# Threading the feed-forward part of six layers into one attention pipeline

**Profiler page.** How to read it: one execution, slowest core, us unless ns; L and a number is a source line. 1 busy time by engine, 2 the same in 40 slices (tenths; PEclk the granted TensorE clock), 3 DMA queues, 4 the chain that set the end, 5 groups by cost and what they waited for, 6 DMA issues and landing times. The chain is left out here.

```text
span 3400.6 us, 173512 instructions
## 1 busy us (share of the span) xinstructions
PE 3093.2 (91%) x70608; PEld 2351.1 (69%) x70608; DVE 2746.3 (81%) x5562; ACT 2513.6 (74%) x8465; POOL 2168.7 (64%) x2156
## 2 busy tenths in 40 slices
PE   6699998989999889999889999898999988999986
PEld 4477776667777657777657777656777765777763
DVE  4589996689998479999478999668999847999946
ACT  3488887378888358888548888737888836888842
POOL 1477775667776467777466777467777656777643
PEclk9799999999999999999899999999999999999987
DMA  2022221022222112222102222102222211222200
GB/s 69 10 58 63 57 60 52 27 56 64 56 60 61 37 38 65 56 60 60 56 17 62 60 57 63 48 27 64 56 62 58 58 35 46 56 62 58 59 26 25
DMA packets 109804, 175.40 MB, mean 52 GB/s; under 512 B 26160, under 2 KB 32432, under 8 KB 108848
## 3 DMA queue, kind: packets, MB, share of 16 engines
q1 hardware_dynamic: 109616, 172.88, 18.7%
HBM read 19.69 MB, written 2.10 MB: 6 GB/s over the span
## 5 line engine op out<-in xcount | busy, mean ns | idle before, releaser
L437 POOL TENSOR_TENSOR rt<-rt,tmp 128x512 f32<-128x512 f32 x768 | 971.5, 1286 | 181.4 <-DVE tmp L1035 181.3
L443 POOL TENSOR_TENSOR rt<-rt,rn 128x512 f32<-128x512 f32 x768 | 777.1, 1043 | 342.0 <-DVE rn L1065 309.5
L858 ACT ACTIVATE pr<-ps,mx 128x64 f32<-128x64 f32 x3072 | 927.5, 371 | 4.7 <-DVE mx L1071 4.3
L858 ACT ACTIVATION_READ_ACCUMULATOR pr<-ps,mx 128x1 f32 x3072 | 795.0, 266 | 0.0
L1034 DVE TENSOR_TENSOR rt<-pu,tab 128x512 f32<-128x512 f32 x768 | 526.5, 686 | 108.6 <-ACT sq L849 89.9
L600 PE MATMUL pu<-w_hi,x_lo 128*128 128x512 f32 x1152 | 534.6, 464 | 55.2 <-DVE tmp L1035 33.8
L849 ACT ACTIVATE sq<-pu 128x512 f32<-128x512 f32 x768 | 448.7, 626 | 162.3 <-PE pu L602 143.5
L1035 DVE TENSOR_TENSOR tmp<-pu,tab 128x512 f32<-128x512 f32 x768 | 522.4, 680 | 0.0
L1042 DVE TENSOR_REDUCE ss<-sq 128x16 f32<-128x1024 f32 x384 | 465.8, 1213 | 5.2
L602 PE MATMUL pu<-w_hi,x_hi 128*128 128x512 f32 x1152 | 466.1, 405 | 0.2 <-issue 0.2
L601 PE MATMUL pu<-w_lo,x_hi 128*128 128x512 f32 x1152 | 462.8, 402 | 0.0
(11 more groups left out here) (150 smaller groups left out, 5893.8 us busy)
## 6 DMA issues: line engine op xcount, KB each, us to landing
vw<-v SPq DMA_DIRECT2D x768, 64.0 KB, 2.0
vw<-v SPq DMA_DIRECT2D x384, 128.0 KB, 2.4
vwx<-v SPq DMA_DIRECT2D x384, 128.0 KB, 2.4
w_in<-wqkv SPq DMA_DIRECT2D x6, 1536.0 KB, 6.1
wo_s<-wo SPq DMA_DIRECT2D x6, 512.0 KB, 7.0
out<-x SPq DMA_DIRECT2D x8, 256.0 KB, 2.3
w_s<-w SPq DMA_DIRECT2D x6, 341.0 KB, 3.1
w_s<-w SPq DMA_DIRECT2D x6, 192.0 KB, 2.9
```

The costliest lines, as they stand in the source:

```text
L437: pool.tensor_tensor(r, r, tmp[:, c, :], ALU.add).then_inc(rope_done, 1)
L443: pool.tensor_tensor(r, r, per_head(rn[:, j % 2, c, :]), ALU.mult).then_inc(norm_done, 1)
L858: e = act.activation(pr[:, j % 2, c, par, :], ps[:, par, c * SLOTS:(c + 1) * SLOTS], ACT.Exp, bias=mx[:, j % 2, par, c:c + 1], accum_out=r ...
```

**Old kernel.**

| quantity | value |
|---|---|
| time, median of 3 runs | 3407.84 us (3404.86 to 3408.29) |
| time of the profiled execution | 3402.39 us |
| span of the profile | 3400.6 us |
| TensorE matmuls (PE), busy | 3093.2 us, 91% |
| TensorE weight loads (PEld), busy | 2351.1 us, 69% |
| VectorE (DVE), busy | 2746.3 us, 81% |
| ScalarE (ACT), busy | 2513.6 us, 74% |
| GpSimd (POOL), busy | 2168.7 us, 64% |
| mean granted clock of TensorE | 0.966 |

**Computes.**

```python
def attn_layer(x, Wqkv, qs, ksc, Wo):
    q, k, v = split(x @ Wqkv)               # 16 heads of 64
    q = rotary(l2norm(q) * qs); k = rotary(l2norm(k) * ksc)
    return local_attention(q, k, v) @ Wo    # each window of 32 sees itself and the one before
def ffn_layer(x, g, bln, W1, b1, W2, b2):
    xn = (x - mu) / jnp.sqrt(var + 1e-05) * g + bln
    a, gate = jnp.split(xn @ W1 + b1, 2, -1)             # 341 columns each
    return a * jax.nn.gelu(gate, approximate=False) @ W2 + b2
for i in range(6):
    x = attn_layer(shift_tokens(x), Wqkv[i], q_scale[i], k_scale[i], Wo[i]) + x
    x = ffn_layer(shift_tokens(x), ln_g[i], ln_b[i], W1[i], b1[i], W2[i], b2[i]) + x
```

**Change tried.** The layers become one pipeline of attention steps, 192 tiles long, filled and drained once. The feed-forward part works on half a sequence (256 columns) and is cut into pieces that stand inside the attention steps: an even step has `down`, `spread_rstd` and `mean`, an odd step `up` and `variance`, three to five half sequences behind attention. It gets SBUF buffers of its own, and shares PSUM banks with the turning of keys (`pt`) and with the applied probabilities (`px`). The next layer's weights are loaded in thirds ahead of time, and are rounded and split in place, in the last step of a layer and the first ones of the next. The first layer's are split during the first attention block.

```diff
+        def sequence_steps(step, g, role):
+            for j in range(NT):
+                step("loop", j, g, [True] * 3, role)
+
+        def pipeline(eng, step, finish, swaps):
+
+
+
+
+
+            for g in range(3):
+                for j in range(NT):
+                    step("first" if g == 0 else "loop", j, g, parts(g * 2 + j // 2), None)
+            if swaps:
+                with eng.Fori(3, B - 1) as g:
+                    sequence_steps(step, g, None)
+                sequence_steps(step, B - 1, "last")
+                with eng.Fori(1, DEPTH) as l:
+                    sequence_steps(step, l * B, "first")
+                    sequence_steps(step, l * B + 1, "second")
+                    with eng.Fori(2, B - 1) as b:
+                        sequence_steps(step, l * B + b, None)
+                    sequence_steps(step, l * B + (B - 1), "last")
             else:
-                feed(n + B + 1, 1, False, False, False, True, B + 1)
-
-        def layers(eng, attend, *steps):
-
-            attend("first", 0, 0, 0, 0, 0)
-            with eng.Fori(0, DEPTH - 1) as l:
-                layer_steps(eng, l, True, attend, *steps)
-            layer_steps(eng, DEPTH - 1, False, attend, *steps)
+                with eng.Fori(3, DEPTH * B) as g:
+                    sequence_steps(step, g, None)
+            for j in range(NT):
+                step("drain", j, DEPTH * B, parts(DEPTH * B * 2 + j // 2), None)
+            for i in range(2, 5):
+                finish(DEPTH * B + i // 2, i % 2, parts(DEPTH * B * 2 + i))
 
         def first_steps(eng, step):
 
...
+            def load_ahead(l):
+
+                sp.wait_ge(lo_split, l * 3)
+                apart(sp)
+                load_weights(l, 0)
+                load_weights(l, 1)
+                sp.wait_ge(tab_ready, l * 4)
+                apart(sp)
+                load_scales(l)
+                sp.wait_ge(w1_split, l)
+                apart(sp)
+                load_up(l)
...
+            def split_weights(l, c):
+
+                at = slice(c * INNER, (c + 1) * INNER)
+                pool.wait_ge(w_high, l * 3 + c + 1)
+                apart(pool)
+                pool.tensor_tensor(w_lo[:, at], w_in[:, c % 2, :], w_hi[:, at].bitcast(F32), ALU.subtract).then_inc(lo_split, 1)
+
...
+            def ffn_step(even, f, centre, norm):
+
+                if even:
+                    if norm:
+                        shift(f - 1)
+                    if centre:
+                        square_centred(f)
+                elif centre:
+                    diagonals(f)
...
+            def attention_step(part, j, g, fed, role):
+
+                t = g * NT + j
+                has = live(part, j)
+                f = g * 2 + j // 2 - 3
+                if has[0]:
+                    for c in range(2):
                         pool.wait_ge(u_read, t * QC + c + 1)
-                        pool.tensor_tensor(r, r, tmp[:, c, :], ALU.add).then_inc(rope_done, 1)
-                    split_x(1 - j % 2, t + 1, l, next_tile(j, b))
+                        pool.tensor_tensor(rt[:, j % 2, c, :], rt[:, j % 2, c, :], tmp[:, c, :], ALU.add).then_inc(rope_done, 1)
+                l = g >> 3
+                if role == "last" and j == 3:
+                    split_weights(l + 1, 0)
+                    tables(l + 1, 0)
+                if role == "first" and j == 1:
+                    split_weights(l, 2)
+                if role == "second" and j == 3:
+                    split_up(l)
+                ffn_step(j % 2 == 0, f, fed[0], fed[1])
+                if has[0]:
+                    for c in range(2, QC):
+                        pool.wait_ge(u_read, t * QC + c + 1)
+                        pool.tensor_tensor(rt[:, j % 2, c, :], rt[:, j % 2, c, :], tmp[:, c, :], ALU.add).then_inc(rope_done, 1)
+                if role == "last" and j == 3:
+                    split_weights(l + 1, 1)
+                    tables(l + 1, 1)
+                if has[0]:
+                    split_x(1 - j % 2, t + 1, sequence(g + (j + 1) // NT, 0) + (j + 1) % NT * P)
                     pool.wait_ge(newton, (t + 1) * NEWTON)
                     for c in range(QC):
                         r = heads8(rt[:, j % 2, c, :])
                         pool.wait_ge(rope_done, t * QC + c + 1)
                         pool.tensor_tensor(r, r, per_head(rn[:, j % 2, c, :]), ALU.mult).then_inc(norm_done, 1)
 
...
+            def turn(j, t, part, cs, up_read):
 
                 if cs[0] == 2:
                     pe.wait_ge(qk_evac, t * 2 + 1)
+                elif up_read is not None:
+                    pe.wait_ge(h_done, up_read)
                 elif part != "first":
                     pe.wait_ge(ot_evac, t - 2)
                 pe.wait_ge(norm_done, t * QC + cs[-1] + 1)
@@ -642,11 +741,13 @@
...
+            def up(f):
+
+                pe.wait_ge(xn_split, f + 1)
+                for c in range(FC):
+                    m = FROWS[c]
+                    to = (pt[0:m, 0, :], pt[0:m, 1, :], px[0:m, 1, :])[c]
+                    for half in range(2):
+                        first = half * FF + c * P
+                        w_h, w_l = w1_hi[:, first:first + m], w1_lo[:, first:first + m]
+                        dst = to[:, half * PART:(half + 1) * PART]
+                        nc.tensor.matmul(dst, w_l, xn_hi[:, :], start=True, stop=False)
+                        nc.tensor.matmul(dst, w_h, xn_lo[:, :], start=False, stop=False)
+                        mm = nc.tensor.matmul(dst, w_h, xn_hi[:, :], start=False, stop=True)
+                    mm.then_inc(mm1_done, 1)
+
+            def down(f):
+
+                pe.wait_ge(h_done, f * FC + FC)
+                for c in range(FC):
+                    mm = nc.tensor.matmul(px[:, 1, PART:2 * PART], w2_s[0:FROWS[c], c, :], hh[0:FROWS[c], c, :],
+                                          start=(c == 0), stop=(c == FC - 1))
+                mm.then_inc(mm2_done, 1)
+
+            def spread_rstd(f):
+
+                pe.wait_ge(diag_done, f * 2 + 2)
+                nc.tensor.matmul(px[:, 1, 0:PART], ones[:, :], diag_lo[:, :], start=True, stop=False)
+                nc.tensor.matmul(px[:, 1, 0:PART], ones[:, :], diag_hi[:, :], start=False, stop=True).then_inc(rb_done, 1)
+
+            def mean(pos):
+                nc.tensor.matmul(px[:, 0, P:P + PART], mean_w[:, :], xs_all[:, bass.ds(pos, PART)], start=True, stop=True)\
+                    .then_inc(mean_done, 1)
+
+            def variance(f):
+
+                pe.wait_ge(lsq_done, f + 1)
+                for k in range(2):
+                    mm = nc.tensor.matmul(px[:, 0, P + k:P + k + 1], lsq[:, k * P:(k + 1) * P], mean_w[:, 0:1], start=True, stop=True)
+                mm.then_inc(lvar_done, 1)
+
+            def ffn_step(even, f, pos, t, has, fed):
+
+                centre, norm, feed = fed
+                if (norm or feed or centre) and has[3]:
+                    pe.wait_ge(pt_evac, t - 2)
+                if even:
+                    if feed:
+                        down(f - 2)
+                    if norm:
+                        spread_rstd(f - 1)
+                    if centre:
+                        if t is None:
+                            pe.wait_ge(resid_done, f * 4 + 4)
+                        mean(pos)
+                else:
+                    if norm:
+                        if has[4]:
+                            pe.wait_ge(ot_evac, t - 3)
+                        up(f - 1)
+                    if centre:
+                        variance(f)
...
+                even = j % 2 == 0
+                up_read = None if even or not fed[1] else f * FC - 1
+                after = None if not fed[0] else (xc_done, f + 1) if even else (lvar_read, f + 1)
+                ffn_step(even, f, pos, t, has, fed)
                 if has[4]:
                     project_output(at[4], t - 4, has[3])
...
                 if has[1]:
-                    turn(at[1], t - 1, part, (0, 1))
+                    turn(at[1], t - 1, part, (0, 1), up_read)
                 if has[0] and not early:
                     project(j, t, part, (2, 3))
                 if has[3]:
-                    apply(at[3], t - 3, pair, has[4], LOW)
...
+            def round_weights(l, c):
+
+                at = slice(c * INNER, (c + 1) * INNER)
+                act.wait_ge(w_load[c % 2], l * 16 + 16 if c == 1 else l * 32 + (32 if c == 2 else 16))
+                apart(act)
+                act.activation(w_hi[:, at], w_in[:, c % 2, :], ACT.Copy).then_inc(w_high, 1)
+
...
+            def gate(f, c):
+
+                m = FROWS[c]
+                act.wait_ge(mm1_done, f * FC + c + 1)
+                apart(act)
+                to = (pt[0:m, 0, :], pt[0:m, 1, :], px[0:m, 1, :])[c]
+                act.activation(gl[0:m, c, :], to[:, PART:2 * PART], ACT.Gelu, bias=b1_s[0:m, FC + c:FC + c + 1])\
+                    .then_inc(gelu_done, 1)
+
+            def round_normed(f):
+
```

(294 more changed lines are left out.)

321 lines of the change are left out of this document (107 added, 214 removed).

**Predicted.** The prediction took TensorE to bound both joined stretches. From 3408 us it took 275 (seams) and 10 (start), added 115 (half columns), 25 (splitting) and 30 (handoffs): 3293 us, forecast as 3300 us, range 3220 to 3385.

**After the run.** Run time went up by 9.7%.

The changed kernel takes 3734.24 us (median of 4 runs, 3729.49 to 3739.01) against 3406.35 us (4 runs): a ratio of 1.0965, 95% interval 1.0946 to 1.0985, some 328 us more. The forecast was a faster kernel, 3300 us (range 3220 to 3385).

What follows compares the result with a forecast made beforehand.

Steps and rivals of the forecast that it cites:

- ScalarE's loads hide: Exp-to-Gelu switches, 192 table loads of 1283 ns, 246 us: most hides behind threaded steps about 3 us longer for TensorE.
- TensorE as the bound of both stretches: TensorE bounds steady attention (busy 97.6 of 100 us) and the feed-forward steps (19.98 of 20 us).
- all handoffs: In threaded steps, the turning of keys waits for the gated product: 0.3 us a half sequence, 30 us added.
- strongest slower case: ScalarE's table loads not hidden, exponents standing behind the gates: 246 us in place of 30, about 3510 us; slower 0.11.
- half the columns cost 115 us: Up projection: 256-column matmuls paced by the 188 ns weight load instead of 122, 2.4 us a sequence, 115 us over 48.
- The seams: Filling and draining where layers and stages meet, some 55 us a layer: removed at five seams, saving 275 us.
- the 10 us at the start: Start of the kernel: splitting the first weights early saves perhaps 10 us.
- Splitting the weights in place: At five seams, splitting weights in place holds projections for about 5 us each, 25 us added.

**Why the prediction was wrong.**

**The main cause.** In every second attention step ScalarE has to go from the Exp table to the Gelu table and back (187 loads of 1283 ns in the run) and does the gates ahead of all exponents. TensorE then has nothing to do for some 4.3 us, because the next scores go into banks that the exponents still read. That wait is 394 us in the run, in 92 pieces, and the matmuls right behind it run at a granted clock of 0.50. With the table switches taken away (Square for Gelu, which computes something else in the same place) and half of the exponents back ahead of the gates, the kernel took 0.9849 of the time before instead of 1.0965, 380 us less, and the wait fell to 125 us. Either alone is not enough: 1.0514 with the switches gone alone, 1.1014 with the order alone.

**The step that failed** is that ScalarE's loads hide. The forecast had TensorE as the bound of both stretches; that held before, not after. It took ScalarE to be busy 88 of 100 us, let most of 246 us of table loads hide because TensorE's steps, which now carry both stages, would be some 3 us longer, and put 30 us for all handoffs (0.3 us for each half sequence, for the turning of keys that waits for the gated product). That handoff cost TensorE 1.2 us in the whole run; the one that had no term, scores waiting for exponents, cost 394 us. While attention runs, a pair of steps, which carries one half sequence, came out at 36.7 us, where TensorE's work is 30.3 us: 25.7 us of attention, and half of the 9.2 us that a sequence took in the feed-forward steps, where the up projection began at 642.60 and again at 651.79 us. That is 6.4 us for each of 92 pairs, some 590 us, of which 4.3 us are the wait for exponents and some 1.6 us the clock (an estimate from the 150 us below). The engines hand work to each other in turns, so ScalarE's time counts where TensorE has run out of other work: in the kernel before, a switch to Gelu and back put into every second attention step of the loops cost 3.1 us each, where its instructions take 2.8 us; 2.1 us of it was TensorE waiting, and 0.9 us its matmuls at a lower granted clock. The forecast's own strongest slower case, loads not hidden, 246 us, named the engine and the order, and was still too small, at about 3510 us: without any switch 263 us of the wait for exponents were left, and the clock had no term.

**The clock** was no term of the sum. The wait of 4.2 us lets the granted clock fall to 0.50; the matmuls behind it (bias, scores, transposes) then take 1.03, 1.19 and 1.12 us, against 0.60, 0.86 and 0.71 us where the wait is 1.4 us. The latter is the kernel with both remedies, and over the run its TensorE is busy 150 us less than that of the changed kernel, with the same instructions. One remedy alone leaves the clock low: TensorE is busy 31 us less with the switches gone, and 5 us less with the order changed. The Trainium skill, TensorE: Matmul & The Clock Gate, Part 1, describes a gate that halves the clock by how busy the array has been; the trace agrees, 1.00 ahead of the wait and 0.50 behind it.

**That half the columns cost 115 us** was wrong as well, the other way. A weight load is recorded with 188 ns, and I took that as the pace of a matmul of 256 columns. The starts in the changed kernel say 0.118 us:

```profile
1064.54 0.28 PE L798 MATMUL pt<-xn_hi,w_hi 128*128 128x256 f32 x1
1064.66 0.28 PE L796 MATMUL pt<-xn_hi,w_lo 128*128 128x256 f32 x1
1064.78 0.28 PE L797 MATMUL pt<-xn_lo,w_hi 128*128 128x256 f32 x1
```

and those of the kernel before, with 512 columns, 0.234 us:

```profile
643.78 0.40 PE L735 MATMUL px<-xn_hi,w_lo 128*128 128x512 f32 x1
644.01 0.39 PE L736 MATMUL px<-xn_lo,w_hi 128*128 128x512 f32 x1
644.25 0.40 PE L737 MATMUL px<-xn_hi,w_hi 128*128 128x512 f32 x1
```

Twice the matmuls at half the spacing: the term is about nothing. The recorded loads overlap one another as well as the matmuls; in this stretch one of 188 ns begins every 0.118 us. The Trainium skill, TensorE: Matmul & The Clock Gate, LDWEIGHTS, gives the columns over 1.2 as the nanoseconds of a load; for 128 that makes an estimate of 107 ns, which fits into the spacing of 118 ns, while the record of 188 ns is longer than both.

**The seams** were right in kind. Between the layers TensorE was busy 14 of 20 us at a granted clock of 0.74 before; afterwards it is busy 85% where the first layers meet (32.22 of 38 us from 652 us on, 33.23 of 39 us from 1238 us on), as in the rest of the run, and the kernel without switches and with half of the exponents first, in which threading still costs some 2 us a pair, takes 1.5% less than the one before. The 275 us for them were not measured by themselves, nor the 10 us at the start. Splitting the weights in place was put at 25 us. In the kernel with both remedies the five pairs of steps at a seam take 35.1 to 36.8 us against 32.3 us, 17 us in all; in the changed kernel they take 37.4 to 37.9 us against a mean of 36.7 us, 5 us in all. The sum with the measured terms, 3408 - 275 - 10 + 590, is 3713 us, with the splitting in the 590; 21 us are left. The same sum with the 32.5 us a pair of the kernel with both remedies (202 us in place of 590) gives 3325 us, where 0.9849 of 3406 is 3355 us: 30 us are left there too. So what is left probably lies in what both kernels share, the seams, the start or the end, where the last half sequences run out alone and TensorE of the changed kernel is busy 26.71 of 40 us at a granted clock of 0.72 (3640 to 3680 us). No run tells these apart.

**What to carry to other kernels.**

Before threading one stage into another, list for each engine what it does between two handoffs, in its own order, and not its share of busy time: an engine at 88% can have too little slack where it matters. Count table switches as work of that path. The Trainium skill, ScalarE: Activation LUTs, Table sets: the hidden batching unit, asks to batch calls by set; here 187 loads among 96 half sequences, together with exponents held back behind the gates, cost more than the removed seams gave. Where two remedies act on the same loop of waits, try them together: one alone can show little or nothing, as the waits that it leaves still bring the clock down.

**What the runs showed of the hardware.**

- In the changed kernel the granted clock is 0.50 before a wait of TensorE of 4.2 us ends, stays there for some 4 us of matmuls and is 1.00 from about 1084 us on. With the table switches gone, a wait of 2.8 us ends at 0.50 as well. Behind a wait of 1.6 us (half of the exponents ahead of the gates) and one of 2.2 us (the kernel before with switches put in), the clock fell to 0.50 only within about 1 us of the return, and projections of 512 columns then started every 0.43 us instead of every 0.23 us. Behind one of 1.4 us (both remedies) it stayed at 1.00.
- Put into the kernel before, 84 switches to Gelu and back of 2.8 us cost 261.6 us, of which 74 us are TensorE's own matmuls taking longer.
- Weight loads of 188 ns each stand behind fp32r matmuls of 256 columns that start every 0.118 us; a load's recorded duration is no bound on the pace.
- A table switch took its 1283 ns and nothing more on ScalarE in the kernel before with switches put in: the first load begins 0.02 us after the squares ahead of it end (1022.74 us), and the one-column Gelu 0.02 us after the load.
